# Row-sum reciprocals once per batch on a compact tile, and the output buffers in another slot

## The edit

The sums are no longer inverted at each chunk on a 128x512 tile of 16-fold equal rows. For each batch `load_sums` brings one row of sums per head into a 128x128 tile `den`, `dve_sums` inverts it, and `store_sums` puts it in DRAM (`o_sums`). `load_o` reads the reciprocals from there, each row broadcast to 16 partitions. For batches 0 to 2 this is done in the next batch's groups 0 and 1, for the last batch in the second feed-forward (chunk 1). The buffers `oT`, `o_in` and `gated2` now lie in the slot of the third last group, and the first `load_o` stands at the end of the second last group's turn in the SyncE queue, no longer in the last group's. `BEGIN` becomes (2, 4, 8): the scaling of chunk 0 at quad 2 (was 7), its projection at quad 4 (was 9), its normalised transposes at quad 8 (was after the last `scores2`). The loops over chunks are unrolled.

```diff
@@ -115,7 +115,7 @@
 MAX0 = 3
 LEAD = 100
 KEEP = 2
-BEGIN = (7, 9, NQ)
+BEGIN = (2, 4, 8)
 
 
 PE_COL, PE_DIAG, DVE_UNIT, ACT_COL, ACT_STEP, POOL_MASK, HOP = 0.42, 280, 690, 0.84, 170, 350, 60
@@ -265,6 +265,7 @@
         k_parts = nc.dram_tensor("k_parts", [3, D, TOK], BF16, kind="Internal").ap()
         v_dram = nc.dram_tensor("v_groups", [B, GROUPS, P, BT, GH * VW], F32, kind="Internal").ap()
         ones_dram = nc.dram_tensor("ones_rows", [ROWS - PARTS, GH * S], BF16, kind="Internal").ap()
+        r_dram = nc.dram_tensor("o_sums", [B, HEADS, S], F32, kind="Internal").ap()
         o_dram = nc.dram_tensor("o_groups", [B, GROUPS, GH, 2, HD, S], F32, kind="Internal").ap()
 
 
@@ -288,10 +289,6 @@
         g_loc = sb("g_loc", [P, 1])
 
 
-        with ExitStack() as r:
-            oT = pair("oT", [P, DK, CW], r)
-            o_in = sb("o_in", [P, 2, DK, CW], F32, r)
-            gated2 = sb("gated2", [P, 2, CW], F32, r)
         with ExitStack() as att:
 
             mwo = pair("mwo", [P, DK, MEM * D], att)
@@ -338,6 +335,11 @@
             for g in (2, 3):
                 slot(g)
             Osb = sb("Osb", [P, 2, CW], F32, r)
+            den = sb("den", [P, HEADS * S // P], F32, r)
+            with ExitStack() as f2:
+                oT = pair("oT", [P, DK, CW], f2)
+                o_in = sb("o_in", [P, 2, DK, CW], F32, f2)
+                gated2 = sb("gated2", [P, 2, CW], F32, f2)
             slot(1)
             PT = sb("PT", [P, 2 * GH, CW], F32, r)
             slot(0)
@@ -389,7 +391,7 @@
                 self.x_done = Tally(sem("x_done" + tag), 2)
                 if self.second:
                     self.o_in = Tally(sem("o_in_done"), 0, 16)
-                    self.o_rec, self.o_div = Tally(sem("o_rec")), Tally(sem("o_div"))
+                    self.o_div = Tally(sem("o_div"))
                     self.oh, self.ol = Tally(sem("oh")), Tally(sem("ol"))
                     self.stored = sem("out_stored")
 
@@ -582,11 +584,13 @@
         def dve_proj_div(dve, f, c):
             dve.wait_ge(f.o_in.sem, f.o_in.after(c * 2 * HEADS + (2 * HEADS - 1)))
             for k in range(DK):
-                dve.reciprocal(o_in[:, 1, k, :], o_in[:, 1, k, :]).then_inc(f.o_rec.sem, 1)
-            for k in range(DK):
-                dve.wait_ge(f.o_rec.sem, f.o_rec.after(c * DK + k))
                 dve.scalar_tensor_tensor(o_in[:, 0, k, :], o_in[:, 0, k, :], g_loc[:, 0:1], o_in[:, 1, k, :],
                                          ALU.mult, ALU.mult).then_inc(f.o_div.sem, 1)
+
+        def dve_sums(dve, b):
+
+            dve.wait_ge(den_in.sem, den_in.after(b * HEADS + HEADS - 1))
+            dve.reciprocal(den[:, :], den[:, :]).then_inc(den_done, 1)
 
         def dve_proj_lo(dve, f, c):
             for k in range(DK):
@@ -614,6 +618,8 @@
                 dve_mul(dve, f, c, j)
                 if n_next is not None and j == 2:
                     dve_proj_div(dve, f, c + 1)
+                if c == 1 and j == 6:
+                    dve_sums(dve, B - 1)
                 if n_next is not None and j == 4:
                     dve_proj_lo(dve, f, c + 1)
             if n_next is not None:
@@ -695,6 +701,8 @@
                 eng.wait_ge(done.sem, done.after(2 * G + i))
                 dst = Q[g][PARTS + s:PARTS + s + 1, i, :, :].rearrange("o h (t q) -> o (h t) q", q=P)
                 eng.dma_start(dst, mx_part[s][:, i, :]).then_inc(mrow_in[i].sem, 16)
+
+        den_in, den_done, r_out = Tally(sem("den_in"), 0, 16), sem("den_done"), Tally(sem("r_out"), 0, 16)
 
         block = ctx.enter_context(nc.Block())
 
@@ -804,12 +812,30 @@
 
             def load_o(b, cc):
 
+                sp.wait_ge(r_out.sem, r_out.after(b))
                 for head in range(HEADS):
                     rows = slice(head % (HEADS // DK) * HD, (head % (HEADS // DK) + 1) * HD)
-                    for part in range(2):
-                        sp.dma_start(o_in[rows, part, head // (HEADS // DK), :],
-                                     o_dram[b, head // GH, head % GH, part, :, cc * CW:(cc + 1) * CW]
-                                     ).then_inc(ffn2.o_in.sem, 16)
+                    cols = slice(cc * CW, (cc + 1) * CW)
+                    sp.dma_start(o_in[rows, 0, head // (HEADS // DK), :],
+                                 o_dram[b, head // GH, head % GH, 0, :, cols]).then_inc(ffn2.o_in.sem, 16)
+                    sp.dma_start(o_in[rows, 1, head // (HEADS // DK), :],
+                                 r_dram[b, head, cols].partition_broadcast(HD)).then_inc(ffn2.o_in.sem, 16)
+
+            def load_sums(b):
+
+                for t in O_out:
+                    sp.wait_ge(t.sem, t.after(b * GROUPS + GROUPS - 1))
+                for head in range(HEADS):
+                    n = P // HEADS
+                    sp.dma_start(den[head * n:(head + 1) * n, :],
+                                 o_dram[b, head // GH, head % GH, 1, 0, :].rearrange("(x q) -> x q", x=n)
+                                 ).then_inc(den_in.sem, 16)
+
+            def store_sums(b):
+
+                sp.wait_ge(den_done, b + 1)
+                sp.dma_start(r_dram[b, :, :].rearrange("h (x q) -> (h x) q", x=P // HEADS), den[:, :]
+                             ).then_inc(r_out.sem, 16)
 
             def store_o(G, qc):
 
@@ -829,14 +855,15 @@
                         load(*after_groups(b, g, 3))
                     if not (last and g == GROUPS - 1):
                         max_rows(sp, *after_groups(b, g, 1), 0)
-                    else:
-                        for t in O_out:
-                            sp.wait_ge(t.sem, t.after(GROUPS - 1))
-                        sp.wait_ge(pv_done.sem, pv_done.after((B * GROUPS - 1) * NQ - 1))
-                        load_o(0, 0)
+                    if b and g == 0:
+                        load_sums(b - 1)
+                    elif b and g == 1:
+                        store_sums(b - 1)
                     store_o(G, 0)
                     if not (last and g == GROUPS - 1):
                         max_rows(sp, *after_groups(b, g, 1), 1)
+                    if last and g == 2:
+                        load_o(0, 0)
 
             sp.wait_ge(am_done.sem, am_done.after(2 * B * BT - 1))
             load(0, 2)
@@ -847,8 +874,7 @@
             store_o(B * GROUPS - 1, 1)
             sp.wait_ge(ffn2.ol.sem, ffn2.ol.after(DK - 1))
             load_o(0, 1)
-            for t in O_out:
-                sp.wait_ge(t.sem, t.after(B * GROUPS - 1))
+            load_sums(B - 1)
 
             def ffn2_pair(b, last=False):
                 for cc in range(2):
@@ -856,13 +882,14 @@
                     if not last:
                         sp.wait_ge(ffn2.ol.sem, ffn2.ol.after((c + 1) * DK + (DK - 1)))
                         load_o(b + 1, cc)
+                    if c == 1:
+                        store_sums(B - 1)
                     sp.wait_ge(ffn2.x_done.sem, ffn2.x_done.after(ffn2.down_at(c) + (CT - 1)))
-                    sp.dma_start(out_v[:, bass.ds(c * CT, CT), :],
-                                 X[:, bass.ds(c * CT, CT), :]).then_inc(ffn2.stored, 16)
-
-            with sp.Fori(0, B - 1) as b:
-                ffn2_pair(b)
-            ffn2_pair(B - 1, True)
+                    sp.dma_start(out_v[:, c * CT:(c + 1) * CT, :],
+                                 X[:, c * CT:(c + 1) * CT, :]).then_inc(ffn2.stored, 16)
+
+            for b in range(B):
+                ffn2_pair(b, b == B - 1)
             sp.wait_ge(ffn2.stored, 16 * CHUNKS)
 
         @block.gpsimd
@@ -967,7 +994,7 @@
             for b in range(B):
                 core_turn(b, b == B - 1)
 
-            with pool.Fori(0, CHUNKS - 1) as c:
+            for c in range(CHUNKS - 1):
                 pool_ffn(pool, ffn2, c, c + (CHUNKS + 1))
             pool_ffn(pool, ffn2, CHUNKS - 1, None)
 
@@ -1152,7 +1179,7 @@
                 core_turn(b, b == B - 1)
 
             act.preload_act_table(ACT.Silu)
-            with act.Fori(0, CHUNKS - 1) as c:
+            for c in range(CHUNKS - 1):
                 act_ffn(act, ffn2, c, c + (CHUNKS + 1))
             act_ffn(act, ffn2, CHUNKS - 1, None)
 
@@ -1390,6 +1417,8 @@
             def core_turn(b, last=False):
                 plan = turns(last)
                 for g in range(GROUPS):
+                    if b and g == 1:
+                        dve_sums(dve, b - 1)
                     for step, a, n in plan[g]:
                         if step == "scores1":
                             row_max(*after_groups(b, g, a[0]), a[1], n, ring_done(b, n))
@@ -1440,7 +1469,7 @@
             for b in range(B):
                 core_turn(b, b == B - 1)
 
-            with dve.Fori(0, CHUNKS - 1) as c:
+            for c in range(CHUNKS - 1):
                 dve_ffn(dve, ffn2, c, c + (CHUNKS + 1), c + 1)
             dve_ffn(dve, ffn2, CHUNKS - 1, None, None)
 
@@ -1724,7 +1753,7 @@
 
             pe.wait_ge(p_done.sem, p_done.after(2 * B * GROUPS * NQ - 1))
```

(2 more changed lines are left out.)

## The computation

```python
x = x + 0.5 * ffn(layernorm(x))
x = x + attn(layernorm(x))
x = x + 0.5 * ffn(layernorm(x))

def ffn(x):      # w_gate, w_up: (1024, 256); w_down: (256, 1024)
    return (silu(x @ w_gate.T) * (x @ w_up.T)) @ w_down.T

def attn(x):     # 16 heads of width 16, causal; 4 memories
    q, k, v = x @ w_q.T, x @ w_k.T, x @ w_v.T
    local_out = softmax(mask(q_h @ k_h.T / 4)) @ v_h      # for each head h
    mem_out = memory read-out of elu(q) + 1, weighted over the 4 memories
    g = sigmoid(gate)
    return (g * mem_out + (1 - g) * local_out) @ w_o.T
```

## The kernel as it stood

| what | value |
| --- | --- |
| time, median of 3 runs | 1338.08 us (1338.0 to 1338.28) |
| the profiled execution | 1339.05 us, span 1337.3 us |
| PE busy | 1252.4 us, 94% |
| DVE busy | 848.5 us, 63% |
| ACT busy | 604.0 us, 45% |
| chain that ended last | PE 71%, issue 9%, DVE 7%, POOL 6%, SPq 3% |
| o_in<-o_groups | 256 transfers of 32 KB, 1.7 us to landing |
| reciprocals of o_in, L585 | 16 of 128x512, median 3320 ns |

### Its profile

One profiled execution on the slowest core, in us unless ns is written; L12 is line 12 of the kernel. 1 busy time (PEld: TensorE's weight loads), 2 busy tenths in 40 slices (PEclk: granted clock), 3 DMA queues, 4 the chain that ended last, 5 costly groups with the idle time before them and its releaser, 6 DMA issues.

```text
span 1337.3 us, 22561 instructions
## 1 busy us (share of the span) xinstructions
PE 1252.4 (94%) x8055; PEld 873.5 (65%) x8104; DVE 848.5 (63%) x1540; ACT 604.0 (45%) x938; POOL 385.1 (29%) x557
## 2 busy tenths in 40 slices
PE   6999999999999888999999999999847999999998
PEld 5888888888888664444444444444216888878887
DVE  5665565555654568888888888888344545555451
ACT  5454351533435211766676766676732222232222
POOL 2352342424334201222222222222202232322323
PEclk9999999999999997999999999999978999999999
DMA  8020110202111565765445665550101111111100
GB/s 284 1 73 28 60 63 17 80 5 75 36 44 64 103 120 80 101 108 89 81 89 101 99 100 92 81 89 18 40 18 48 40 47 31 42 33 34 47 16 16
DMA packets 84258, 86.68 MB, mean 65 GB/s; under 512 B 15804, under 2 KB 67004, under 8 KB 83900
## 3 DMA queue, kind: packets, MB, share of 16 engines
q1 hardware_dynamic: 83976, 85.48, 30.0%
q10 hardware_dynamic: 192, 0.02, 0.0%
HBM read 51.48 MB, written 33.58 MB: 64 GB/s over the span
## 4 chain that ended last, share of the span: by engine, by line
PE 71%; issue 9%; DVE 7%; POOL 6%; SPq 3%; ACT 2%; DMA 1%; POOLq 0%; DVEq 0%; ACTq 0%
PE big L500 18%; PE bank L522 12%; PE bank L1676 11%; PE bank L1642 10%; PE big L1661 10%; PE bank L500 6%; POOL gT_l L641 3%; DVE o_in L585 2%; SPq L810 2%; DVE X L1305 1%; POOL sig_l L893 1%; POOL part_l L887 1%; PE bank L1639 1%; DVE part_mx L1367 1%; PE bank L481 1%
## 5 line engine op out<-in xcount | busy, mean ns | idle before, releaser
L1367 DVE TENSOR_REDUCE part_mx<-bank 128x1 f32<-128x512 f32 (+2 forms) x576 | 364.4, 686 | 64.7 <-PE bank L1642 62.5
L1127 ACT ACTIVATE PT<-big 128x1024 f32<-128x1024 f32 (+3 forms) x384 | 298.1, 810 | 189.3 <-PE big L1661 188.7
L1642 PE MATMUL bank<-K,Q 96*128 96x128 bf16 (+2 forms) x1280 | 201.1, 266 | 8.8 <-DVE part_mx L1367 3.7
L1661 PE MATMUL big<-Q,K 99*128 99x512 bf16 (+3 forms) x768 | 189.3, 330 | 17.7 <-ACT PT L1127 17.7
L558 ACT ACTIVATE silu<-big 128x512 f32<-128x512 f32 x128 | 76.5, 598 | 280.8 <-PE big L500 263.8
L947 POOL TENSOR_SCALAR_AFFINE_SELECT PT<-PT 128x256 f32<-128x256 f32 x256 | 103.7, 408 | 325.1 <-ACT PT L1127 321.8
L1642 PEld LDWEIGHTS bank<-K,Q 96*128 96x128 bf16 x1280 | 102.3, 98 | 114.4 <-DVE part_mx L1367 56.6
L1676 PE MATMUL bank<-PT,Vg 128*32 128x512 f32 (+3 forms) x1536 | 166.2, 505 | 2.0 <-DVE xT_l L492 1.6
L522 PE MATMUL bank<-wd_h,gT_h 128*128 128x256 f32 x512 | 147.9, 289 | 6.9 <-POOL gT_l L641 6.9
L641 POOL TENSOR_TENSOR gT_l<-gated,gT_h 128x512 fp32r<-128x512 f32 x64 | 84.5, 1321 | 213.8 <-ACT gT_h L564 213.8
L641 POOL TENSOR_TENSOR gT_l<-silu,gT_h 128x512 fp32r<-128x512 f32 x64 | 84.7, 1325 | 207.5 <-ACT gT_h L564 207.5
(11 more groups left out here) (207 smaller groups left out, 2035.0 us busy)
## 6 DMA issues: line engine op xcount, KB each, us to landing
Q<-q_parts SPq DMA_DIRECT2D x192, 64.0 KB, 5.0
K<-k_parts SPq DMA_DIRECT2D x96, 128.0 KB, 5.5
v_groups<-va SPq DMA_DIRECT2D x32, 256.0 KB, 2.5
Vg<-v_groups SPq DMA_DIRECT2D x16, 512.0 KB, 7.8
o_groups<-Osb SPq DMA_DIRECT2D x32, 256.0 KB, 2.5
o_in<-o_groups SPq DMA_DIRECT2D x256, 32.0 KB, 1.7
X<-in_x SPq DMA_DIRECT2D x8, 512.0 KB, 9.7
out<-X SPq DMA_DIRECT2D x8, 512.0 KB, 3.0
```

The lines of the kernel that those rows point to most:

```text
L1127: act.activation(PT[:, h0:h0 + 2, 0:w], st[:, :, 0:w], ACT.Exp, scale=SCALE).then_inc(p_done.sem, 1)
L1367: dve.tensor_reduce(part_mx[:, g % 2, col:col + (nh - 1) * CT + 1:CT, slot], s, AX.X, ALU.max).then_inc(ring_free.sem, 1)
L1642: last = pe.matmul(s[:, j * nk * P:(j + 1) * nk * P], Q[g][0:PARTS, qt // CT, h0 + j, qt % CT * P:(qt % CT + 1) * P], K[g][0:PARTS, h0 + j ...
L1661: last = pe.matmul(big[pair][:, j * CW:j * CW + w], K[g][0:ROWS, h, kb * P:(kb + 1) * P], Q[g][0:ROWS, qc, h, CW - w:CW], start=True, stop ...
```

## On the chip

| | median | runs | profiled execution |
| --- | --- | --- | --- |
| before | 1338.18 us | 1338.0 to 1339.38, 4 runs | span 1337.3 us |
| changed | 1307.16 us | 1304.88 to 1308.73, 4 runs | 1308.73 us, span 1307.0 us, clock 0.981 |

What follows compares the result with a forecast made beforehand. TensorE was taken as near full except at attention's hand-over and in chunks, where VectorE's reciprocals hold it up. 1338.1 - 6 (hand-over) - 6.5 (second load) - 15 (chunks) + 1.5 (additions) = 1312 us, between 1303 and 1321.

Steps and rivals of the forecast that it cites:

- Steady chunks: Second feed-forward: without reciprocals, TensorE's 2.1 us idle of 40.2 goes; six chunks give 13 us plus clock, 15 us.
- 2 to 5 us of clock: Six steady chunks: every other one takes 1.6 us more at granted clock 0.96; removing the wait perhaps gains this.
- The second load: After attention's end: data still come 17 us later, then 7 us of reciprocals go, 6.5 us off.
- The hand-over: Attention to second feed-forward: data at about 968 instead of 974, no reciprocal behind; attention ends 4 to 8 us before 1002.7.
- The additions: Each batch: one small reciprocal, estimated 0.8 us, three inside attention, and 17 small SyncE transfers; 1 to 2 us in all.
- The way to slower that was named: Sum loads delay row-maximum stores some 7 us in three batches, early halt costs net 15 us, chunks keep period: about 1350 us.

## Afterwards

### Why the prediction was right, and where its terms were off

**The cause.** The gain of 31 us comes from taking the two 128x512 reciprocals out of VectorE's work in each chunk of the second feed-forward, where TensorE waited for VectorE. Left out of the kernel before, with nothing put in their place and nothing else changed, they gave 33.7 us (1305.0 against 1338.7 us): 19.4 us in the six steady chunks, 6.4 us at the hand-over from attention, 5.5 us at the second load, and the rest in small differences. Put back into the changed kernel, with everything else kept, they cost 37 us (1344.2 against 1307.2 us). The other parts of the change gave nothing as a sum: with the wide reciprocals back, the changed kernel was 0.4% slower than the kernel before. But that sum hides two parts that cancel. BEGIN holds the quads of the last attention group at which chunk 0's scaling, projection and transposes are put in. With these three as before and the rest of the change kept the kernel took 1295.1 us, 10 us less than the kernel before without its reciprocals; the early BEGIN gave 12 us away. Unrolling the loops alone gave 1337.5 us, no difference that can be told.

**Steady chunks: forecast 15 us, measured 22.4.** The forecast said that without the reciprocals TensorE's 2.1 us of idle time in each of six chunks would go, 13 us, and perhaps 2 to 5 us of clock. The first holds: the windows show 38.06 us busy of 40.2 before and 37.2 of 37.2 after. The clock held too, but the forecast of 15 us took the low end of it. Three of the six chunks ran 1.6 us longer at a granted clock of 0.96, which makes 4.8 us. Such chunks stand in all three kernels that have the wide reciprocals (three of six before, four of six in each of the two others) and in none of the 18 chunks of the three kernels without them, so the dip hangs on the wait, though seven of the 18 chunks with the wait had no dip.

The remaining 4.7 us (22.4 less 12.9 and 4.8) had no term in the forecast. They are matmul pace at a shown clock of 1.00: the up projection's matmuls go at 0.229 us each instead of 0.234, the 24 projection matmuls take 2.92 us instead of 3.04, and the first 72 of the down projection 8.62 us instead of 8.73. The 24 go with the unrolling, since they take 3.04 to 3.06 us in both looped kernels and 2.91 to 2.92 in all unrolled ones. For the up projection no run names the cause. Without the reciprocals a chunk took 37.3 to 37.4 us unrolled and 37.8 looped. With them the unrolling made a chunk at full clock 0.4 us shorter too (39.8 against 40.2 us), but one more of the six chunks ran at 0.96, which is why unrolling alone showed nothing in the time. Why one more did is open.

On the clock, the Trainium skill says in "TensorE: Matmul & The Clock Gate", Part 1, section "What's actually happening", that "the default state is throttled, and activity releases the throttle". The traces agree in direction: with a wait of 2.15 to 2.27 us in each chunk 11 of 18 steady chunks had a granted clock of 0.96, and without any wait all 18 had 1.00.

**The second load: forecast 6.5 us, measured 5.9.** From attention's end until the up projection is released it was 25.7 us before and 19.8 after, 26.5 with the reciprocals back. The 17 us that were forecast for the 32 loads are what is left, and they are the same in all kernels (17 to 18 us). Here the forecast was right in mechanism and in size.

**The hand-over: forecast 4 to 8 us, measured 2.** This is the term that failed, and it failed in the price of the halt. The forecast saw that ScalarE would halt after quad 1 instead of quad 6 of the last group, and still kept 6 us of some 13. The data came as forecast (expected at about 968, scaling began at 968.7 us), and the scaled tile's split in two parts started at 969.5 instead of 981.4. With only the BEGIN quads put back to (7, 9, 12) and everything else of the change kept, the kernel took 1295.1 us, and the stretch from the second last group's output copy to attention's end shrank from 43.7 to 31.4 us. So the earlier loads and the compact sums were worth 14.3 us there (45.7 to 31.4), and the early BEGIN gave 12.3 of them back. Of the 14.3 us, 6.4 came when the reciprocals alone were left out of the kernel before; no run parts the rest among the new slot, the earlier loads and a steadier clock.

The early BEGIN halts ScalarE for 10.35 us with nearly the whole group still ahead, where the old one leaves 1.75 us of idle time: 7.7 us of exponentials and output copy (1.09 + 0.66 + 1.94 + 0.60 + 3.42) run inside the wait with the old BEGIN and behind it with the early one. In the early case TensorE also stands still for 10.7 us, and then runs the output projection at a granted clock of 0.54, its lower level for nearly all of 9.7 us; those 24 matmuls take 5.3 us there and 3.2 us at 1.00, after a wait of 2.2 us. That fits some 2 of the other 4.6 us, but no run parts the terms. Nor was the halt tested apart from the rest of BEGIN: the run moved the scaling, the projection and the transposes back together.

**The additions: forecast 1 to 2 us, measured about nothing.** The small reciprocal takes 0.94 us, near the estimated 0.8, and three of them stand in attention with 17 small transfers for each batch. The second last group's output copy came at 957.1 against 957.0 us. Over all kernels that mark stood at 957.0 to 958.8 us in the three without this work in attention and at 955.1 to 957.1 in the three with it (in one of them a copy stood in place of the small reciprocal), so no cost shows, though a cost of 1 us would be hard to see in it. The way to slower that was named had two halves. The first, loads of sums that hold back the row maxima by some 7 us in three batches, left no sign. The second, an early halt that costs more than it saves, was real and 12 us in size, but the hand-over as a whole still came out 2 us shorter. The 1350 us given for this way do not come out of its own terms: 21 and 15 us more and 6.5 us less than 1338.1 are about 1368 us.

The terms that were too low (chunks by 7) and too high (hand-over by 4) partly cancelled, so the total, 1307 against 1312 us forecast, looks better than its parts. That closeness is in part luck; the direction and the main mechanism, TensorE waiting for VectorE's reciprocals, were not.

### What to carry to other kernels

A slow elementwise operation on data with equal rows belongs where the rows are not yet repeated: a 128x128 reciprocal for each batch instead of four 128x512 ones is 0.94 us against 13 us of VectorE, and in this kernel it was worth 34 to 37 us because the large ones stood in front of what TensorE waited for. When work that needs late data is put into an engine's stream of instructions, place it where the data arrive, not as early as possible: at the early place ScalarE stood still for 10.35 us with the exponentials of quads 2 to 6 behind the halt, and having the three steps four or five quads earlier cost 12 us. And test a bundle by its parts, since one of them can eat what another earns.

### What the runs showed of the hardware

- VectorE's reciprocal took 3.32 us for 128x512 f32 and 0.94 us for 128x128, so 6.2 ns for each further element of a partition, against a median of 0.70 us for the 128x512 scaling beside it. The Trainium skill, "VectorE: DVE Perf Modes", section "First, the fixed hardware budget", says that the reciprocal runs as an iterative divide with a repeat count of 8; the trace fits that, with about 4.7 times the scaling's time (3.32 against 0.70 us).
- Loads that broadcast one 2 KB row to 16 partitions cost no more than loads of 16 rows: 1.8 us to landing for both kinds.
- The same up-projection matmul had two paces at a granted clock shown as 1.00: 0.229 and 0.234 us, so 21.99 or 22.40 us for a chunk's 96. A run of 48 such matmuls in the first feed-forward (from 106 us on) goes at 0.233 in the kernel before and in the changed one. The cause is open.
- In the last attention group the granted clock, over the 9.6 to 9.7 us from the split of the scaled tile on, was 0.63 where TensorE's wait there was 13.85 or 7.45 us, 0.54 where it was 10.74 us, and 1.00 where it was 2.18 us.
- Executions of the kernel before ranged over 0.45% (1334.6 to 1340.6 us), and the second last group's copy moved between 955.1 and 958.8 us from kernel to kernel, so the hand-over had to be measured from that mark and not from the start.
